# First edges of node groups as plain words in a table, loaded four at a time ahead of SyncE's wait

### What does this kernel compute?

```python
def conv(h, i):
    msg = h[src] * edge_weight[:, None]
    agg = jax.ops.segment_sum(msg, dst, num_segments=N)
    return agg @ W_rel[i] + b_rel[i] + h @ W_root[i]
h = x
for i in range(2):
    h = relu(conv(h, i))
x = layernorm(x + conv(h, 2))

src_feat = x[src]
for g in range(3):                      # group = clip(edge_types // 10, 0, 2)
    msg = msg + (group == g)[:, None] * (src_feat @ W[g] + b[g])
out = segment_sum(msg, dst); deg = maximum(segment_sum(1, dst), 1)
x = layernorm(x + relu(out / deg[:, None]))
```

### Which lines change?

The two packed words of a group become eight plain words: the starts of the three windows with a zero behind them, then those of the four. The starts are no longer halved. VectorE copies them into the table where it shifted and merged them before. SyncE loads four words by one call into four registers, now ahead of its wait for the buffer, and uses them as they are. The calls, waits and sizes of the transfers stay.

```diff
-HALF_BITS = 14
-HALF_MASK = (1 << HALF_BITS) - 1
+GROUP_WORDS = 2 * NG
...
-THIRDS = Windows(3, -(-GD // 3), P, 7)
-TILES = Windows(NG, P, 112, 6)
-REACH = max(THIRDS.reach, TILES.reach)
+THIRDS = Windows(3, -(-GD // 3), P, 0)
+TILES = Windows(NG, P, 112, NG)
+REACH = SLOTS
...
-        starts_word = sb("starts_word", [P, 2], I32)
+        starts_word = sb("starts_word", [P, GROUP_WORDS], I32)
-        words = sb("words", [1, 2 * NGP], I32)
+        words = sb("words", [1, GROUP_WORDS * NGP], I32)
...
                 def load_windows(l, g):
 
+                    kind = wins(l)
+                    at = words[0:1, bass.ds(GROUP_WORDS * g.n + kind.word, NG)]
+                    _, starts_of = nc.values_load_multi_w_load_instructions(
+                        at, engines=[mybir.EngineType.SP])
                     sp.wait_ge(s_node_p, nth(l * NGP + g.n, 4))
-                    word = sp.value_load(words[0:1, bass.ds(2 * g.n + l // LAYERS, 1)])
-                    half = word & HALF_MASK
-                    kind = wins(l)
-                    for j in range(kind.count):
-                        if j:
-                            shift = HALF_BITS + kind.bits * (j - 1)
-                            half = sp.snap(half + ((word >> shift) & ((1 << kind.bits) - 1)))
+                    for j, start in enumerate(starts_of[:kind.count]):
                         if passes_edges(l):
                             sp.dma_start(win[0:kind.edges, g.slot(4), j, 0:D],
-                                         plain_rows[bass.ds(2 * half, kind.edges), :]).then_inc(s_win[g.slot(4)], 16)
+                                         plain_rows[bass.ds(start, kind.edges), :]).then_inc(s_win[g.slot(4)], 16)
                         else:
                             sp.dma_start(win[0:kind.edges, g.slot(4), j, :],
-                                         edge_rows[bass.ds(2 * half, kind.edges), :]).then_inc(s_win[g.slot(4)], 16)
+                                         edge_rows[bass.ds(start, kind.edges), :]).then_inc(s_win[g.slot(4)], 16)
...
-            dve.tensor_copy(starts_i[:, :], starts[:, :])
-            dve.drain()
-            dve.tensor_scalar(starts_i[:, :], starts_i[:, :], 1, None, ALU.logical_shift_right)
-            dve.drain()
-            for w, (kind, cols) in enumerate(((THIRDS, (0, NG + 1, NG + 2)), (TILES, range(NG)))):
...
+            dve.memset(starts_word[:, THIRDS.count:NG], 0)
+            dve.tensor_copy(starts_word[:, 0:1], starts[:, 0:1])
+            dve.tensor_copy(starts_word[:, 1:THIRDS.count], starts[:, NG + 1:CUTS])
+            dve.tensor_copy(starts_word[:, NG:GROUP_WORDS], starts[:, 0:NG])
             dve.drain().then_inc(s_find, 1)
```

More of the change, by code:

```diff
@@ L103, with __init__ @@
 class Windows:
-    def __init__(self, count, nodes, edges, bits):
-        self.count, self.nodes, self.edges, self.bits = count, nodes, edges, bits
+    def __init__(self, count, nodes, edges, word):
+        self.count, self.nodes, self.edges, self.word = count, nodes, edges, word
         self.spans = [(j * nodes, min((j + 1) * nodes, GD)) for j in range(count)]
-        self.reach = 2 * (HALF_MASK + (count - 1) * ((1 << bits) - 1)) + edges
-THIRDS = Windows(3, -(-GD // 3), P, 7)
-TILES = Windows(NG, P, 112, 6)
-REACH = max(THIRDS.reach, TILES.reach)
+THIRDS = Windows(3, -(-GD // 3), P, 0)
+TILES = Windows(NG, P, 112, NG)
+REACH = SLOTS
 def wins(l):
@@ L235, in gnn_kernel @@
     share_dram = nc.dram_tensor("share_dram", (SLOTS,), F32, kind="Internal").ap()
-    starts_dram = nc.dram_tensor("starts_dram", (NGP, 2), I32, kind="Internal").ap()
+    starts_dram = nc.dram_tensor("starts_dram", (NGP, GROUP_WORDS), I32, kind="Internal").ap()
     agg_tiles = agg.rearrange("(t p) d -> t p d", p=P)
@@ L272, in gnn_kernel @@
         starts = sb("starts", [P, CUTS])
-        starts_i = sb("starts_i", [P, CUTS], I32)
-        starts_step = sb("starts_step", [P, 1], I32)
-        starts_word = sb("starts_word", [P, 2], I32)
+        starts_word = sb("starts_word", [P, GROUP_WORDS], I32)
         bias_parts = sb("bias_parts", [P, GRADES * D], BF16)
```

### Where does the old version spend its time?

How to read it: one execution, slowest core, us unless ns; L and a number is a source line. 1 busy time by engine, 2 the same in 40 slices (tenths; PEclk the granted TensorE clock), 3 DMA queues, 4 the chain that set the end, 5 groups by cost and what they waited for, 6 DMA issues and landing times.

```text
span 1471.9 us, 36271 instructions
## 1 busy us (share of the span) xinstructions
PE 1205.8 (82%) x6476; PEld 866.7 (59%) x6476; DVE 997.2 (68%) x3908; ACT 727.9 (49%) x1674; POOL 835.0 (57%) x1153
## 2 busy tenths in 40 slices
PE   0799999999579997788478786777659999989984
PEld 0688888777458876566355554555425555545554
DVE  3566665555646554444369997787817999989997
ACT  0244443222134442122048886776824777767776
POOL 5776666551277776551377665553067666656620
PEclk9999999999889999999789999889979999999995
DMA  2699999999668889999679998999726676679985
GB/s 71 176 317 301 304 301 319 359 351 352 211 200 274 275 261 312 349 370 365 225 239 337 335 327 310 363 349 363 246 81 171 215 216 210 211 242 290 289 277 189
DMA packets 293060, 403.04 MB, mean 274 GB/s; under 512 B 43478, under 2 KB 202839, under 8 KB 292970
## 3 DMA queue, kind: packets, MB, share of 16 engines
q10 hardware_dynamic: 87120, 266.66, 48.9%
q1 hardware_dynamic: 180538, 83.67, 21.4%
q0 software_dynamic: 25312, 51.78, 12.9%
HBM read 222.77 MB, written 179.16 MB: 273 GB/s over the span
## 4 chain that ended last, share of the span: by engine, by line
PE 22%; DMA 18%; issue 17%; DVE 13%; SPq 12%; ACT 5%; POOL 5%; ACTq 3%; DVEq 1%; POOLq 0%
SPq L545 7%; PE ps_node L1260 6%; PE ps_node L1251 6%; DMA feat_t<-spill 5%; DVE ln_stats L998 5%; POOL gather_ring L645 5%; PE ps_pair L1283 4%; SPq L537 3%; DMA win<-edge_rows 3%; DMA win<-plain_rows 3%; DVE ps_pair L966 3%; ACT kept L1470 3%; ACT rows L1470 2%; DVE ln_mv L1009 2%; PE ps_pair L1219 2%
## 5 line engine op out<-in xcount | busy, mean ns | idle before, releaser
L645 POOL DMA_INDIRECT gather_ring<-h,src_ring x588 | 569.2, 968 | 254.7 <-issue 146.9
L1260 PEld LDWEIGHTS ps_node<-place,win 128*128 128x128 f32 x1764 | 290.0, 197 | 231.9 <-issue 181.8
L1260 PE MATMUL ps_node<-place,win 128*128 128x171 f32 (+1 forms) x1764 | 320.5, 318 | 68.2 <-DMA win<-plain_rows 62.3
L1416 ACT ACTIVATE next_t<-ps_node,rel_bt 128x512 f32<-128x512 f32 x294 | 200.0, 680 | 256.1 <-PE ps_node L1260 219.7
L940 DVE TENSOR_SCALAR place<-iota_row,window_node,window_weight 128x171 f32<-128x171 f32 (+1 forms) x882 | 281.4, 375 | 0.4
L979 DVE COPY rows<-ps_pair 128x512 f32<-128x512 f32 x196 | 135.4, 691 | 190.5 <-PE ps_pair L1283 187.8
L1251 PE MATMUL ps_node<-feat_t,root_w 128*128 128x512 f32 x380 | 207.2, 628 | 53.0 <-DMA feat_t<-spill 50.2
L1470 ACT ACTIVATE rows<-resid,ln_shift,ln_rstd 128x128 f32<-128x128 f32 x576 | 235.8, 481 | 22.6 <-issue 22.5
L645 POOL DMA_INDIRECT gather_ring<-in_x,src_ring x196 | 187.9, 959 | 70.8 <-issue 56.1
L1283 PE MATMUL ps_pair<-rel_w,next_t 128*128 128x128 f32 x1568 | 207.1, 275 | 1.8 <-ACT next_t L1416 1.6
L1283 PEld LDWEIGHTS ps_pair<-rel_w,next_t 128*128 128x128 f32 x1568 | 196.7, 191 | 3.0 <-ACT next_t L1416 2.0
(11 more groups left out here) (113 smaller groups left out, 1140.3 us busy)
## 6 DMA issues: line engine op xcount, KB each, us to landing
h<-rows ACTq DMA_DIRECT2D x121, 512.0 KB
win<-plain_rows SPq DMA_DIRECT2D x588, 64.0 KB
edge_rows<-edge_out ACTq DMA_DIRECT2D x98, 264.0 KB
feat_t<-in_x_t ACTq DMA_DIRECT2D x49, 512.0 KB
plain_rows<-gather_ring ACTq DMA_DIRECT2D x98, 256.0 KB
resid<-in_x ACTq DMA_DIRECT2D x49, 512.0 KB
out_x<-rows ACTq DMA_DIRECT2D x49, 512.0 KB
spill<-next_t ACTq DMA_DIRECT2D x46, 512.0 KB
```

The source lines that it names most:

```text
L645: pool.indirect_dma_start(out=gather_ring[:, k.slot(4), j, 0:D], out_offset=None, in_=h_tabs[l][:, :], in_offset=bass.IndirectOffsetOnAxis ...
L1260: op = pe.matmul(bank[:, lo:hi], rows_j[:, 0:D], place_j, start=False, stop=(j == kind.count - 1))
L1416: act.activation(next_t[:, g.slot(4), :], ps_node[b][:, :], func, bias=rel_bt[:, l:l + 1]).then_inc(s_next, 1)
```

### What were the times without the change?

| | |
|---|---|
| median of 3 runs (lowest to highest) | 1467.18 us (1463.16 to 1479.16) |
| span of the profiled execution | 1471.9 us, 36271 instructions |
| busy: PE / DVE / ACT / POOL | 1205.8 / 997.2 / 727.9 / 835.0 us (82 / 68 / 49 / 57%) |
| DMA, mean over the span | 403.04 MB, 274 GB/s |
| the first three layers' window loads | up to about 1050 us of the span |

### What was expected?

It took the loop of SyncE's window loads, their use and the buffer's release as the bound. 20 to 45 us of saved SyncE time plus part of about 20 us: 30 us off 1467, predicted 1438 us, range 1398 to 1473.

### Faster or slower?

The kernel now needs 1.0% less time.

The changed kernel takes 1463.03 us (median of 20 runs, 1447.04 to 1473.97). The kernel before, in the same measurement, takes 1479.95 us (20 runs). The ratio is 0.9896, 95% interval 0.9864 to 0.9927: 17 us by the medians, 15 us or 1% by the ratio. The ratio compares the fast executions of both kernels alone, while the medians take in all 20, so it is not quite their quotient. The profiled executions took 1471.9 us before and 1454.4 us after, 17.5 us apart.

The account below looks back on a forecast made before the run.

Parts of the forecast that it names:

- unpacking that SyncE no longer does: SyncE's window issues: 0.1 to 0.15 us saved for each of three or four issues, 0.3 to 0.5 us a group.
- The estimate of SyncE's time: Over 392 groups, dropping shifts and masks at the window issues saves about 120 to 200 us of SyncE's time.
- the share that reaches the end: Of SyncE's saved time, a sixth to a quarter shortens the kernel, some 20 to 45 us.
- hidden loads: Word loads moved ahead of SyncE's buffer wait: hidden in 72 groups, up to 72 x 0.28, about 20 us, part counted.
- the reason given for the small share: DMA engines busy 0.90 of 480 to 800 us, 0.98 to 1050, queue earlier issues; then TensorE is busy 353.39 of 422.
- The shorter packing: VectorE's work before the first windows gets shorter; counted as nothing, since other transfers gate those windows.
- The strongest way to the other side: SyncE's four-word load costs four loads, 0.83 us more a group; about 40 us lost, 1505 us; slower by over 1%: 0.12.

### Why was the prediction right in kind and too large?

Forecast was a fall from 1467 to 1438 us, 2%, by unpacking that SyncE no longer does. Measured was a ratio of 0.9896 (0.9864 to 0.9927), 17 us. The 1467 us were the median of three runs; twenty put the kernel before at 1479.95 us, so the falls are compared here and not the times they end at.

**Main cause of the gain: SyncE's own instructions held the loop, and the change takes about 0.4 us a group off them.** In the steady part of the second layer SyncE's instructions were 38.3% of the chain of waits, and are 3.7% after (24.8% in an execution with only VectorE's old packing added, so the size of the fall varies). The trace has 2156 fewer register operations of SyncE's at the lines that issue the window loads. With plain words and the load put back behind the wait the kernel took 1462.42 us, ratio 0.988 (0.9836 to 0.9924): the whole gain, within the intervals. With packed words and only the load moved ahead, with one counter increment added to carry the wait and a load that took 107 ns longer, it took 1485.91 us, ratio 1.0048 (1.0013 to 1.0083): no gain. Plain words also let a window start at an odd row, which no run tests apart; the bytes moved are the same (403.04 and 402.99 MB). In the third layer, where about half of the lead was gained, the chain before was led by the feature loads (20.1%) and not by SyncE; how SyncE's shorter work came to help there is not shown.

**The estimate of SyncE's time held.** The prediction put it at 120 to 200 us over 392 groups; the traces give about 155: 137.6 us more of waiting, and 17.5 us less span. Its price of 0.1 to 0.15 us for the unpacking of each issue stood on no row of the trace; what the traces show is 0.4 us a group, the longer load already taken off.

**The step that failed is the share that reaches the end.** The prediction counted a sixth to a quarter of the saved time, 20 to 45 us, and part of 20 us more for loads that the wait for the buffer would hide; the 30 us that it took for the sum is already low for these terms. A ninth arrived, 17 us of about 155, and hidden loads gave nothing that can be told: with the load put back behind the wait, SyncE waited there 162 times with a load of 310 ns still to come, and the kernel was no slower. The runs, ordered by SyncE's own work against the kernel before (an estimate from the waits and spans of the traces, good to some 20 us), show the shape. The changed kernel with half of the rows is not in it, since its profiled execution took 8 us more than the median of its runs:

| what SyncE does | own work, us | ratio |
|---|---|---|
| packed words, window loads of half the rows in layers two and three (slower issue) | +54 | 1.0175 |
| packed words, load ahead of the wait | +42 | 1.0048 |
| kernel before | 0 | 1 |
| plain words, old packing kept on VectorE | -139 | 0.9882 |
| plain words, load behind the wait | -155 | 0.988 |
| the whole change | -155 | 0.9896 |
| starts worked out without any load (other rows) | -415 | 0.9852 |

On the side of more work the time climbs; past the change it lies nearly flat, for with the load left out another 260 us less work gave 0.4%. Between 0 and 139 us less no run stands, so where it bends is not known. Of the 155 us 137.6 became waiting for edge stores and for products: the gain was capped by the next paths behind SyncE, which were nearly as long. The prediction saw that SyncE was close to full, but took a fixed fraction of the saving in place of asking how long the next path is.

**Whether the reason given for the small share was right stays open.** The prediction said that the DMA engines, busy for 0.90 to 0.98 of these stretches, would queue the earlier issues. With the second and third layers' window loads cut to half their rows, 19 MB fewer, the DMA engines' share of 480 to 800 us fell from 0.91 to 0.82, and yet the changed kernel took 1464.57 us, ratio 0.9901 (0.9856 to 0.9946), the same as without the cut. At the 311 GB/s of that stretch 19 MB are some 60 us of transfer, so bytes alone do not set the time. But the cut also made SyncE's issues slower, 469 instead of 333 ns, 80 us more of its work in all, and SyncE had 35.1% of the second layer's chain (3.7% and 24.8% in two executions with full loads); a gain from the shorter transfers can have been spent there. What took over in the second layer of the changed kernel itself, by the chain of waits, is TensorE's products (49.1% of the chain, 15.7% before) with the feature loads (16.8%, 5.8% before); all transfers in that chain went from 31.3% to 44.8%, in these two executions. No run relieved TensorE or the feature loads, and none the transfers without slowing SyncE, so that these now hold the loop is read from the chain and was not tested.

**The shorter packing was counted as nothing, and nothing of it can be told.** With the old packing kept beside the new table the ratio was 0.9882 (0.9846 to 0.9919), the same as without it. The changed kernel's first window load comes 3.6 us earlier in the trace, and 2.6 us of lead are there at the second layer's, but 3 us are 0.2% of the time, too little for these intervals.

**The strongest way to the other side did not happen.** It was that a load of four words costs four loads, for 1505 us (its terms give 1507). The load is one instruction with a median of 352 ns, where the load of one word took 277. The Trainium skill (Runtime: NRT & Kernel Launch, Instruction fetch mechanics) puts register loads at about 200 ns a register even in bulk, and speaks there of loads that go out to memory; by it three more words would cost some 600 ns, an estimate. The trace, where the table lies in SBUF, differs: 75 ns for three more.

### What carries over to other kernels?

Count a DMA queue's own instructions by the group and compare the sum with the step: an engine that issues and unpacks can hold a loop although the profile never calls it busy, and its waits say whether it comes late. When such an engine is relieved, ask how long the next path is, for the gain ends there: here 155 us freed gave 17, and another 260 us gave 0.4% more, which the intervals do not separate from nothing. A cut of bytes that is meant to test the transfers has to be read in the trace too: here it left the time as it was, but it also made each issue slower, so that a gain could be hidden.

### What was not expected of the hardware?

- Issuing a window transfer of 64 rows took SyncE a median of 468 ns, one of 128 rows 338 ns, with the same row length of 512 B. Half the bytes in the window loads of two layers, with these slower issues, made the kernel before 1.75% slower (1.01 to 1.0251 times its time). Why the smaller transfer takes longer to issue was not tried.
- SyncE's load of four words into registers took 352 ns in the median (310 with the load behind the wait), that of one word 277 ns (384 with the load ahead of it): the place of the load changes its time about as much as three more words do.
